# A transformer block on eight cores: the softmax normalization moved from VectorE to GpSimd, and causal masks one step later

**Profiler page.** How to read it: one execution, slowest core, us unless ns; L and a number is a source line. 1 busy time by engine, 2 the same in 40 slices (tenths; PEclk the granted TensorE clock), 3 DMA queues, 4 the chain that set the end, 5 groups by cost and what they waited for, 6 DMA issues and landing times.

```text
span 1380.4 us, 19536 instructions; the slowest of 8 cores (1361.2 to 1380.4 us)
## 1 busy us (share of the span) xinstructions
PE 1210.6 (88%) x5265; PEld 485.4 (35%) x5304; DVE 793.8 (58%) x1423; ACT 529.6 (38%) x957; POOL 120.5 (9%) x171
## 2 busy tenths in 40 slices
PE   2879787777878887799999999999998999999996
PEld 1333232222322222233444344444443444344342
DVE  6884443675676888321266588888874534511121
ACT  3665798658676666611455211122110011000000
POOL 3211010121111011000000000000000000000000
PEclk9999898989988987799999999999999999999998
DMA  9467895867786678979666437476449134487783
GB/s 184 118 171 159 214 231 148 230 174 200 222 210 216 187 198 187 137 158 207 250 190 188 141 119 174 133 178 120 133 96 196 45 91 107 107 183 170 168 196 77
DMA packets 349001, 228.22 MB, mean 165 GB/s; under 512 B 290144, under 2 KB 304864, under 8 KB 348896
## 3 DMA queue, kind: packets, MB, share of 16 engines
q1 hardware_dynamic: 315696, 176.35, 52.1%
q0 software_dynamic: 30896, 42.23, 13.7%
q10 hardware_dynamic: 2304, 8.39, 1.8%
HBM read 184.72 MB, written 50.46 MB: 170 GB/s over the span
## 4 chain that ended last, share of the span: by engine, by line
PE 62%; DVE 13%; DMA 9%; issue 8%; ACT 5%; SPq 2%; DVEq 1%; POOL 0%; ACTq 0%; POOLq 0%
PE pb L605 30%; PE pb L623 15%; PE pb L681 5%; DMA ar<-s_rec 4%; PE pb L584 4%; ACT ar L805 3%; PE pb L713 3%; PE pb L697 3%; DMA s_rec<-ar 2%; DVE ar L1030 2%; DVE ar L1032 1%; DMA ar<-s_n 1%; PE pb L552 1%; SPq L483 1%; DVE ar L912 1%
## 5 line engine op out<-in xcount | busy, mean ns | idle before, releaser
L605 PE MATMUL pb<-ar 128*128 128x512 fp8e4 x2048 | 462.9, 387 | 0.9 <-DVE ar L876 0.9
L805 ACT ACTIVATE ar<-pb,ar 128x512 bf16<-128x512 f32 (+3 forms) x522 | 264.5, 606 | 128.7 <-PE pb L697 127.9
L605 PEld LDWEIGHTS pb<-ar 128*128 128x128 bf16 x2048 | 196.4, 96 | 265.9 <-issue 1.6
L623 PE MATMUL pb<-ar 128*128 128x512 fp8e4 x1024 | 233.5, 388 | 12.5 <-DMA ar<-s_n 9.6
L780 ACT ACTIVATE ar<-pb,ar 128x512 f32<-128x512 f32 x128 | 88.0, 688 | 377.4 <-PE pb L605 375.5
L681 PE MATMUL pb<-ar 128*128 128x512 bf16 x487 | 140.0, 415 | 45.0 <-DVE ar L1057 20.1
L954 DVE SCALAR_TENSOR_TENSOR ar<-pb,ar 128x512 f32<-128x512 f32 x128 | 94.2, 741 | 129.9 <-PE pb L605 129.2
L713 PE MATMUL pb<-ar 128*65 128x512 bf16 (+3 forms) x502 | 145.1, 374 | 26.0 <-DVE ar L1048 19.1
L623 PEld LDWEIGHTS pb<-ar 128*128 128x128 bf16 x1024 | 98.3, 96 | 147.2 <-issue 17.8
L697 PE MATMUL pb<-ar 64*128 64x512 bf16 (+3 forms) x502 | 118.4, 371 | 21.4 <-ACT ar L805 16.7
L792 ACT ACTIVATE ar<-ar 128x1024 bf16<-128x1024 f32 x96 | 103.2, 1075 | 1.9 <-DMA ar<-w_down 1.9
(11 more groups left out here) (85 smaller groups left out, 765.8 us busy)
## 6 DMA issues: line engine op xcount, KB each, us to landing
ar<-w_gate SPq DMA_DIRECT2D x64, 512.0 KB, 5.4
ar<-w_up SPq DMA_DIRECT2D x64, 512.0 KB, 5.2
ar<-w_down SPq DMA_DIRECT2D x64, 512.0 KB, 5.9
ar<-x SPq DMA_DIRECT2D x32, 512.0 KB, 5.1
s_n<-ar POOLq DMA_DIRECT2D x32, 512.0 KB, 6.0
ar<-s_n SPq DMA_DIRECT2D x64, 256.0 KB, 7.5
ar<-s_rec POOLq DMA_DIRECT2D x32, 256.0 KB, 6.9
s_acc<-ar ACTq DMA_DIRECT2D x16, 512.0 KB, 7.6
```

Of the source, the lines that this page charges most:

```text
L605: ins = e.matmul(self.P[g % 6][:], nT[t % 4][:, c // 4, c % 4 // 2, c % 2], codes[:, c // 4, c % 4, 512 * oc:512 * oc + 512], start=(c == ...
L623: ins = e.matmul(self.P[6 + half][:], n2T[s % 2][:, c // 4, c % 4 // 2, c % 2], md[:, c // 4, c % 4, 512 * half:512 * half + 512], start=( ...
L805: ins = e.activation(out=self.p_sb[loc][at["ring"]][:, q0 - 512 * j:q1 - 512 * j], in_=self.P[at["bank"]][0:128, q0 - st["wlo"]:q1 - st["w ...
```

**Timings so far.**

| what | before |
|---|---|
| time, median of 3 runs (lowest to highest) | 1390.15 us (1382.96 to 1392.01) |
| profiled execution: its own time; span of the slowest core | 1381.99 us; 1380.4 us |
| spans of the eight cores | 1361.2 to 1380.4 us |
| busy: PE, DVE, ACT, POOL | 1210.6, 793.8, 529.6, 120.5 us |
| VectorE's multiplications by reciprocals (L904), 64x1024 | 32, mean 1216 ns, 38.9 us |
| causal masks (L1048), 128x128 | 256, mean 216 ns, 47.0 us |
| from 138 to 620 us, share of the chain of waits: reciprocals' broadcast; their store | 12.1%; 5.6% |

**Reference program.**

```
xn = layernorm(x)
# attention: 16 heads of 64, causal, ALiBi slopes
scores = q @ k.T / 8 + bias[head]          # masked above the diagonal
attn = exp(scores) / sum(exp(scores))
a = (attn @ v) @ w_out + b_out
# feed-forward: ternary weights, 8-bit activations, inner width 4096
gate = silu(bitlinear(xn, w_gate)); up = bitlinear(xn, w_up)
y = x + a + bitlinear(gate * up, w_down)
```

**Change tried.** Half `i`'s multiplications leave VectorE's order. GpSimd does, in one go (`gp_norm`): wait for the reciprocals, store them, wait, broadcast them, wait, multiply twice. The event list has only `nrec` left, at 8 instead of 10 us of estimated time behind a half; what waited for VectorE's `dve_norm` now waits for `gp_norm`. A mask stands in VectorE's order one key later, behind the next key's projections and weight chunks; the matmul that needs it stays where it was, three keys behind its score.

```diff
@@ attn_order
                     if key in PLAN[(head(s, loc), qh)]:
                         order.append(("score", s, qh, loc) + key)
+                        scored.append(("mask", s, qh, loc) + key)
...
+                while scored and scored[0][4:] != key or scored and scored[0][1:3] != (s, qh):
+                    order.append(scored.pop(0))
                 if si >= 3:
                     pv(s, qh, keys[si - 3])
+            order += scored
+            scored = []
             for key in keys[-3:]:
                 pv(s, qh, key)
...
-                first = max(now, norm[-1][0] - 12.0 if norm else 0.0)
-                norm += [(first + 10.0, ("nrec", i)), (first + 10.0, ("nbc", i)),
-                         (first + 22.0, ("nmul", i, 0)), (first + 23.0, ("nmul", i, 1))]
+                first = max(now, norm[-1][0] if norm else 0.0)
+                norm.append((first + 8.0, ("nrec", i)))
@@ tensor
             if t % 8 == 0:
-                e.wait_ge(self.dve["dve_norm"], 30 if t == 0 else 32)
+                e.wait_ge(self.gp["gp_norm"], 30 if t == 0 else 32)
@@ vector
         for ev in ORDER:
-            if ev[0] == "score":
+            if ev[0] == "mask":
                 self.dve_mask(e, ev[1:])
...
                 if i >= 2:
-                    e.wait_ge(self.dve["dve_norm"], 2 * (i - 1))
+                    e.wait_ge(self.gp["gp_norm"], 2 * (i - 1))
...
-            elif ev[0] == "nmul":
-                self.dve_nmul(e, ev[1], ev[2])
...
-            if t in (5, 6):
-                self.dve_nmul(e, 15, t - 5)
...
-    def dve_nmul(self, e, i, loc):
-        c0 = 1024 * (i % 2)
-        e.wait_ge(self.d["d_rbc"], 32 * (i + 1))
-        e.wait_ge(self.dve["dve_evac"], 4 * (i + 1))
-        e.tensor_tensor(out=self.afm[SEQ[i // 2]][64 * loc:64 * loc + 64, c0:c0 + 1024], in0=self.o_un[loc][0:64, c0:c0 + 1024],
-                        in1=self.rbc[loc], op=ALU.mult).then_inc(self.dve["dve_norm"], 1)
@@ gpsimd
             elif ev[0] == "nrec":
-                self.gp_nrec(e, ev[1])
-            elif ev[0] == "nbc":
-                self.gp_nbc(e, ev[1])
-        self.gp_nrec(e, 15)
-        self.gp_nbc(e, 15)
+                self.gp_norm(e, ev[1])
+        self.gp_norm(e, 15)
...
+    def gp_norm(self, e, i):
+
+        self.gp_nrec(e, i)
+        self.gp_nbc(e, i)
+        c0 = 1024 * (i % 2)
+        e.wait_ge(self.d["d_rbc"], 32 * (i + 1))
+        for loc in range(2):
+            e.tensor_tensor(out=self.afm[SEQ[i // 2]][64 * loc:64 * loc + 64, c0:c0 + 1024], in0=self.o_un[loc][0:64, c0:c0 + 1024],
+                            in1=self.rbc[loc], op=ALU.mult).then_inc(self.gp["gp_norm"], 1)
```

More of the change, by code:

```diff
@@ L130, in attn_order @@
              for s in range(8) for qh in range(2)}
-    projs, now = 0, 0.0
+    projs, now, scored = 0, 0.0, []
     def proj(s):
@@ L396, in signals @@
         self.act = sems("act_sqrt act_xT act_xn act_y act_vout act_exp act_abs act_out act_silu")
-        self.dve = sems("dve_own dve_var dve_rstd dve_amax dve_qs dve_nb dve_qk dve_mask dve_evac dve_recip dve_norm "
+        self.dve = sems("dve_own dve_var dve_rstd dve_amax dve_qs dve_nb dve_qk dve_mask dve_evac dve_recip "
                         "dve_wsum dve_wrec dve_wsv dve_code dve_out dve_dq dve_h dve_n2b dve_y")
-        self.gp = sems("gp_xb")
+        self.gp = sems("gp_xb gp_norm")
     def chunk_read(self, e, n):
@@ L975, in dve_quant @@
         if t == 0:
-            e.wait_ge(self.dve["dve_norm"], 32)
+            e.wait_ge(self.gp["gp_norm"], 32)
         for hf in range(2):
@@ L1121, in gp_nbc @@
         if i > 0:
-            e.wait_ge(self.dve["dve_norm"], 2 * i)
+            e.wait_ge(self.gp["gp_norm"], 2 * i)
         for loc in range(2):
```

**Forecast.** No engine was taken as full; TensorE loses time waiting on engines with fixed orders, VectorE above all. With about 27 us of waits gone and the feed-forward unchanged, 1390 - 27 = 1363 us, range 1344 to 1384.

**Outcome.** Slower: a run takes 0.93% more time than it did.

The changed kernel takes 1400.78 us in the median of 14 runs (1389.94 to 1416.41), the kernel before, run beside it, 1386.32 us (14 runs). In some executions four of the cores ran at a lower granted clock (0.91 to 0.92 against 0.94 to 0.95 in one of them); where that made a run slow, it counts in the median and not in the ratio. The ratio of the times is 1.0093, with a 95% interval of 1.0064 to 1.0123: slower by just under one per cent. The profiled execution took 1397.9 us; its slowest core spans 1396.3 us.

What follows compares the result with a forecast made beforehand.

Steps and rivals of the forecast that it cites:

- 27 were forecast: Attention stage: about half of TensorE's 54.5 us of waits for VectorE's evacuations and masks was expected to go.
- The later mask: VectorE's order in attention: placing the mask later was to cut VectorE's waits for ScalarE; no separate size given.
- The estimate of two or three microseconds for a multiplication: GpSimd in attention: two or three us per two-input multiplication, estimated from its 128x1024 cast of 1.04 us.
- the change takes away these 45.2 us and 38.9 us of multiplying from VectorE: Attention: VectorE loses 45.2 us waiting for the reciprocals' broadcast and 38.9 us multiplying; not all 84 us count.
- a few microseconds for contention and new waits: Attention: contention and new waits may take back as much as the few us a denser TensorE gains in clock.
- half of TensorE's 54.5 us of waits: Attention: of TensorE's 20.1 and 15.3 us for projections' evacuation and 19.1 for masks, about 27 us go.
- some 25 us for a half's whole chain, shorter than the half that passes before its sums are overwritten: GpSimd in attention: a half's chain takes some 25 us and finishes before its sums are overwritten.
- The strongest way to the other side: Attention: later masks and copies behind GpSimd's chain delay TensorE, giving 1405 us; slower by over 1% had chance 0.07.
- The clock: Attention: a denser TensorE may gain a few us of granted clock, which was 0.85 to 0.90.

**Why the prediction was wrong.**

The forecast was 1363 us, faster by 2%; the kernel became slower by 0.9% (1400.78 against 1386.32 us, ratio 1.0093).

**The main cause.** Two costs of running the multiplications on GpSimd ate what their move won, and more. First, while GpSimd multiplies, operations of VectorE are held up. With the transfer of a half's softmax sums issued by ScalarE and not by GpSimd, whole products on GpSimd gave a ratio of 1.0018 to the kernel before, 128 of each product's 1024 columns (the others left out) 0.9865, and each product done twice 1.0290; VectorE's masks and the two steps in which it codes weights (the masks and codings) took 219.3, 195.3 and 263.9 us. That is 1.5 points, some 21 us, for seven eighths of the multiplications, or 1.2 points, some 17 us, if one outlying execution of the kernel before (1393.04 us, the others 1374.19 to 1376.86) is left out of that ratio. Second, GpSimd issues its transfers in one order with its waits. A half's softmax sums stood behind the previous half's whole chain (store, broadcast, multiplications) in 8 of 16 halves, and VectorE stood at the reciprocals for 63.8 us on the slowest core. Letting ScalarE issue that transfer took the ratio from 1.0093 to 1.0018, some 10 us. By the start of the out-projection, the end of the attention stage, the first is worth 15.2 us and the second 18.5, and the interval of the run with an eighth is a point to either side; that both are at work is shown, which is the larger is open.

**What was right.** There was something to win: with the sums issued by ScalarE and seven eighths of each product left out, the kernel took 0.9865 of the time (0.9767 to 0.9964), about 19 us less, or 14 without that one execution, where 27 were forecast. That VectorE's wait for a transfer was what could be won is not shown: in this kernel it waits for transfers as long as before (37.6 against 37.7 us in the mean of the cores), and what is gone from VectorE is the multiplying and a part of its waits for ScalarE (51.4 to 34.1 us). The later mask did cut those waits, as forecast. The estimate of two or three microseconds for a multiplication was right (2.43 us in the mean, 1.22 on VectorE). The Trainium skill, page "GPSIMD Engine Reference", section "3.1 Elementwise — side-by-side cycle accounting", gives GpSimd's addition of two fp32 tensors 1.96 times VectorE's time; here, for a multiplication, it is 2426 to 1216 ns in the mean, 2.0 times, so the trace agrees.

**The step that failed first: "the change takes away these 45.2 us and 38.9 us of multiplying from VectorE".** The multiplications left, but VectorE's busy time fell by 14.3 us, from 793.8 to 779.5, because masks and codings grew by 23.9 us on the slowest core. Single masks lasted 2.37 us where the longest had been 0.23, as long as the multiplication beside them. And the wait of 45.2 us for the broadcast came back as a wait of 63.8 us for the sums, ahead of the reciprocals. The sum allowed a few microseconds for contention and new waits and set them off against a gain of clock. So its main term, half of TensorE's 54.5 us of waits, did not go: the same three waits, for projections' evacuation and masks, were 8.5, 9.9 and 33.6 us after, 52.0 together, and all of TensorE's waits for VectorE rose from 71.2 to 86.7 us in the mean of the cores. The Trainium skill, page "Perfetto Trace Analysis", section "Optimizing Scalar/DVE Operations", warns that work handed from VectorE to GpSimd might not help because the two share a port; the run with an eighth of each product agrees: it took 0.9865 of the time, and whole products 1.0018.

**The second: "some 25 us for a half's whole chain, shorter than the half that passes before its sums are overwritten".** The length was about right: between 154.7 and 177.3 us one half's chain took 22.6 us, transfers included. The deadline was the wrong one. What is due next in GpSimd's order is not the overwriting of those sums but the transfer of the next half's, and some halves end closer together than that: in the kernel before, the sums of the first three were issued at 159.47, 177.01 and 196.13 us, 17.5 and 19.1 us apart. In the changed kernel those of the third were ready at 190.7 us and were issued at 202.25.

**The strongest way to the other side: the later masks, 1405 us.** The time came out near it, for another reason. With the masks moved alone the kernel took 0.9973 of the time (0.9954 to 0.9992), and with the chain on GpSimd and the masks at their old place 1.0207 (1.0163 to 1.0252), so moving the masks helps in both. That TensorE would wait longer for them was right (33.6 and 13.5 us against 19.1 and 2.1). Most of that rise comes with their new place: in the mean of the cores TensorE waited 17.6 us for masks before, 31.1 with the masks moved alone, 20.6 with the chain on GpSimd alone and 40.7 with both. It did not make the kernel slower: with the masks moved alone, VectorE's waits for ScalarE fell by more, from 51.4 to 25.1 us.

**The clock.** I allowed for a few microseconds from a busier TensorE; it was less busy (370 us of 482, against 380), and the granted clock was 0.88, 0.88 and 0.82 in the three stretches of the stage, against 0.88, 0.90 and 0.85 before.

**What to carry to other kernels.**

Before work is moved to an idle engine, ask what that engine already has in its order behind the place: a transfer that it issues there inherits every wait put in front of it, and its reader is where the loss shows. And work moved from VectorE to GpSimd was not free for VectorE here: look at the maximum, not the median, of VectorE's durations while GpSimd runs, because a few operations that wait out a whole GpSimd instruction are easily missed (the masks' median was 218 ns before and after, their maximum 228 and 2368). When a stall vanishes and the time does not fall, look for the same time under a new name in the list of waits.

**What the runs showed of the hardware that I had not expected.**

- 32 multiplications of 64 x 1024 on GpSimd (76.6 us) made VectorE's masks and codings 24.0 us longer than an eighth of each did (219.3 against 195.3 us), and 32 more, each behind the first, made them another 44.6 us longer. On the slowest cores GpSimd's busy time differed by 57.2 and 81.0 us, so that is 0.42 and 0.55 us for each microsecond of it: not in proportion.
- The blocked operations are the masks (up to 2.37 us) and the two coding steps from SBUF to SBUF (up to 2.98 us where 0.89 had been the longest). Copies out of PSUM took at most 0.69 us in both kernels, and the third step of the coding, a transpose that goes from SBUF to SBUF as well, 445 ns in the mean and 447 at most in both.
- GpSimd's own multiplication lasted 2.33 us at least, 2.34 in the median and 3.58 at most. Beside the longest, which began at 503.38 us, a coding step of VectorE that began at 503.96 kept its 0.80 us, which fits that here GpSimd was the one that waited.
